# The exact pass over flagged heads: a list of flagged heads walked by position, in place of bit masks tested batch by batch and head by head

### Which function is being tuned?

```python
xn = layernorm(x)
q, k, v = heads(xn @ Wq + bq), heads(xn @ Wk + bk), heads(xn @ Wv + bv)   # 16 heads of 8
scores = einsum('bhqd,bhkd->bhqk', q/|q|, k/|k|) / (sigmoid(mean(xn) @ Wt + bt) + 0.5)
vals, idx = top_k(scores, 64)                   # of 256
attn = zeros.at[idx].set(softmax(vals))
out  = (attn @ v) @ Wo + bo
gate = sigmoid(xn @ Wg + bg)
y = x + gate*out + (1 - gate)*xn + xn @ sign(Wf).T
```

### What was edited?

The marks become a list. `flag_rows` adds its four marks into `bad_unit`, and matmuls sum it with one unit (batch and head) on each partition, 128 units in each of 4 columns; a lower-triangular matrix of ones gives each flagged unit its place in the list, a comparison with the row 0..511 makes one-hot rows, and a last matmul with the units' numbers lays out the list. GpSimd makes the tables. All this stands in step B + 3 of the pipeline, where `flag_rows` stood at group 6 before; `flag_bits` in the last step is gone.

The exact pass walks the list's positions by nested loops of 2, 4, 4, 4 and 4, skipping a subtree that begins behind the list's end. Batch and head are register values, so the unit's code stands once. Each unit does what `prepare`, `head` and `finish` did. Scores are copied out of PSUM by ScalarE in place of VectorE; the next unit's q and k are loaded as soon as the scores are taken; the batch's other loads come behind them; the values of one head alone are summed, behind the rounds; and the attention is written back to DRAM after each unit.

```diff
-        def exact_pass(eng, prepare, head, finish):
-            with eng.Fori(0, B // H) as j:
-                batches = eng.value_load(batch_bits[:, bass.ds(j, 1)], ...)
-                with eng.Fori(0, H) as k:
-                    with eng.If(((batches >> k) & 1) > 0):
-                        b = j * H + k
-                        heads = eng.value_load(head_bits[:, bass.ds(b, 1)], ...)
-                        prepare(b)
-                        for h in range(H):
-                            with eng.If(((heads >> h) & 1) > 0):
-                                head(b, h)
-                        finish(b)
+        def exact_pass(eng, unit):
+            n = eng.value_load(n_units, min_val=0, max_val=B * H)
+            def level(k, base):
+                stride = math.prod(FANS[k + 1:])              # FANS = (2, 4, 4, 4, 4)
+                with eng.Fori(0, FANS[k]) as j:
+                    p = eng.snap(base + j * stride, min_val=0, max_val=B * H - 1)
+                    with eng.If((n - p) > 0):
+                        if k + 1 < len(FANS):
+                            level(k + 1, p)
+                        else:
+                            u = eng.value_load(unit_list[:, bass.ds(p, 1)], ...)
+                            unit(eng.snap((u & (B * H - H)) >> 4, ...), eng.snap(u & (H - 1), ...))
+            level(0, 0)
...
 SyncE
+            def unit(b, h):
+                taken(sp, "used", 1)
+                ... k_stack and 3 q_stack loads, by bass.ds(h, 1) ...
                 taken(sp, "free", 1)
+                taken(sp, "saved", 16)
                 ... v_parts, attn, base_r, gate_r, xn_r loads ...
-            def head(b, h):
-                taken(sp, "used", 1)
-                ... k_stack and 3 q_stack loads ...
...
 TensorE, step B + 3
+                    if static(i) and i == B + 3 and g == 3:
+                        pe.wait_ge(s_flags, 4)
+                        for c in range(NU):                    # NU = 4
+                            for t in range(T):
+                                mm = pe.matmul(p_cnt[:, c:c + 1], bad_unit[...], one_bf[:, :], ...)
+                    if static(i) and i == B + 3 and g == 4:
+                        pe.wait_ge(s_flags, 7)
+                        pe.wait_ge(s_tables, 5)
+                        ... 1 + 3 + 4 matmuls: places, number of units ...
+                    if static(i) and i == B + 3 and g == 6:
+                        pe.wait_ge(s_flags, 10 + NU)
+                        pe.wait_ge(s_tables, 6)
+                        for c in range(NU):
+                            mm = pe.matmul(p_cnt[0:1, 0:B * H], unit_id[:, c:c + 1], listed[c], ...)
...
 ScalarE
+            def unit(b, h):
                 act.copy(scale_now[:, :], escale_r[:, bass.ds(b, 1)]).then_inc(x_sems["scale"], 1)
                 taken(act, "scale", 1)
-            def head(b, h):
-                taken(act, "copied", 1)
+                taken(act, "score", T)
+                act.sem_inc(x_sems["used"], 1)
+                for t in range(T):
+                    act.copy(probs[:, 0, t, :], x_score[t]).then_inc(rounds[t], 1)
                 ... exp, copies of the transposed weights, attnT ...
+                act.dma_start(attn_dram[b], attn[...]).then_inc(x_sems["saved"], 16)
                 taken(act, "res", 1)
                 act.dma_start(out_v[b], res[:, :, :]).then_inc(x_sems["out"], 16)
...
 VectorE
-            def prepare(b):
-                taken(dve, "load", 16 * N_LOAD)
-                ... values of all 16 heads ...
-            def head(b, h):
-                taken(dve, "score", T)
-                for t in range(T):
-                    dve.tensor_copy(probs[:, 0, t, :], x_score[t]).then_inc(rounds[t], 1)
...
+            def unit(b, h):
                 ... eight rounds of max and match_replace, the kept weights ...
+                taken(dve, "load", 16 * N_LOAD)
+                ... values of head h ...
                 taken(dve, "av", 1)
                 ... attn of the head, then res as before ...
```

More of the change, by code:

```diff
@@ L15 @@
+import math
 from contextlib import ExitStack
@@ L66 @@
 STEPS = 8
+NU = B * H // P
 SLOT = {"c3": 1, "t": 0, "c0": 0, "x": 2, "f": 1, "c1": 2, "c2": 0, "v": 2}
 TURN = (7, 3)
+FANS = (2, 4, 4, 4, 4)
 def static(i):
@@ L152, in build @@
         eight = sb("eight", [P, 2, 8])
-        bit_value = sb("bit_value", [1, H])
         eight_i = sb("eight_i", [P, 2, 8], I32)
@@ L316, in build @@
         s_t0 = csig("s_t0", lambda i: 2 * on("front", prev(i)))
-        s_bias, s_brow, s_kept, s_flags, s_bits = sem("s_bias"), sem("s_brow"), sem("s_kept"), sem("s_flags"), sem("s_bits")
+        s_bias, s_brow, s_kept, s_flags, s_tables = sem("s_bias"), sem("s_brow"), sem("s_kept"), sem("s_flags"), sem("s_tables")
         s_aTc = csig("s_aTc", back())
@@ L323, in build @@
         s_pchain = sem("s_pchain")
-        head_bits = mask_a[0][0:1].rearrange("p a t s -> p (a t s)").bitcast(I32)[:, 0:B]
-        batch_bits = mask_a[1][0:1].rearrange("p a t s -> p (a t s)").bitcast(I32)[:, 0:B // H]
+        dead = lambda m: m[:, :, :, :].rearrange("p a t s -> p (a t s)")
+        place = dead(mask_a[0]).bitcast(F32)
+        place_i = dead(mask_a[1]).bitcast(I32)
+        unit_list = dead(mask_a[1])[0:1].bitcast(I32)
+        tri_f = dead(mask_a[2]).bitcast(F32)[:, 0:P]
+        tri = dead(mask_a[2])[:, 2 * P:3 * P]
+        unit_i = dead(mask_a[2]).bitcast(I32)[:, 192:196]
+        unit_f = dead(mask_a[2]).bitcast(F32)[:, 196:200]
+        unit_id = dead(mask_a[2]).bitcast(F16)[:, 400:404]
+        flag_f = dead(mask_a[2]).bitcast(F32)[:, 204:208]
+        flag_b = dead(mask_a[2])[:, 416:420]
+        rank = dead(mask_a[2]).bitcast(F32)[:, 212:216]
+        n_units = dead(mask_a[2])[0:1].bitcast(I32)[:, 216:217]
+        listed = [dead(mask_d[c // 2]).bitcast(F16)[:, (c % 2) * B * H:(c % 2 + 1) * B * H] for c in range(NU)]
         bad_left = qkvg[:, :, :].rearrange("p t c -> p (t c)").bitcast(BF16)[:, 0:2 * B * T * HH]
         bad_tie = qkvg[:, :, :].rearrange("p t c -> p (t c)").bitcast(BF16)[:, 2 * B * T * HH:4 * B * T * HH]
[L331 to L336, removed]
+        bad_unit = bad_tie
         bias_low = qkvg[:, :, :].rearrange("p t c -> p (t c)")[:, 0:5 * D]
@@ L340, in build @@
         x_sems = {n: sem(f"x_{n}") for n in (
-            "load", "free", "stack", "used", "scale", "score", "copied", "exp", "probs", "prT", "prTc", "av", "attn", "aT", "aTc", "y", "res", "out", "round0", "round1", "chain")}
+            "load", "free", "stack", "used", "saved", "scale", "score", "exp", "probs", "values", "prT", "prTc", "av", "attn", "aT", "aTc", "y",
+            "res", "out", "round0", "round1", "chain")}
         s_done = sem("s_done")
         s_go = {n: sem(f"s_go_{n}") for n in ("sp", "pe", "act", "dve")}
-        values_x = qkvg[:, :, :].rearrange("p t c -> p (t c)")[:, 0:T * H * (DH + 1)].rearrange("p (t h d) -> p t h d", t=T, h=H)
+        values_x = qkvg[:, :, :].rearrange("p t c -> p (t c)")[:, 0:T * (DH + 1)].rearrange("p (t d) -> p t d", t=T)
         x_tr = slot[0][:, 0:512]
@@ L456, in taken @@
             eng.sem_clear(x_sems[name])
-        def exact_pass(eng, prepare, head, finish):
-            with eng.Fori(0, B // H) as j:
-                batches = eng.value_load(batch_bits[:, bass.ds(j, 1)], min_val=0, max_val=2 ** H - 1)
-                with eng.Fori(0, H) as k:
-                    with eng.If(((batches >> k) & 1) > 0):
-                        b = j * H + k
-                        heads = eng.value_load(head_bits[:, bass.ds(b, 1)], min_val=0, max_val=2 ** H - 1)
-                        prepare(b)
-                        for h in range(H):
-                            with eng.If(((heads >> h) & 1) > 0):
-                                head(b, h)
-                        finish(b)
+        def exact_pass(eng, unit):
[8 more added lines that the diff above has]
+                        else:
+                            u = eng.value_load(unit_list[:, bass.ds(p, 1)], min_val=0, max_val=B * H - 1)
+                            unit(eng.snap((u & (B * H - H)) >> 4, min_val=0, max_val=B - 1), eng.snap(u & (H - 1), min_val=0, max_val=H - 1))
+            level(0, 0)
         block = ctx.enter_context(nc.Block())
@@ L555, in _ @@
             sp.sem_inc(x_sems["used"], 1)
+            sp.sem_inc(x_sems["saved"], 16)
             sp.sem_inc(x_sems["out"], 16)
-            def prepare(b):
+            def unit(b, h):
+                taken(sp, "used", 1)
+                sp.dma_start(k_stack[0:STACK, 0:S],
+                             parts_dram[b][1:2, :, :, bass.ds(h, 1)].rearrange("c p d h s -> (c h) (p d) s").broadcast_to([PARTS, PARTS * DH, S])
+                             ).then_inc(x_sems["stack"], 16)
+                for a in range(PARTS):
+                    sp.dma_start(q_stack[a * PARTS * DH:(a + 1) * PARTS * DH, 0:S],
```

(128 more changed lines are left out.)

### What did one profiled run look like?

One profiled execution on the slowest core, in us unless ns is written; L12 is line 12 of the kernel. 1 busy time (PEld: TensorE's weight loads), 2 busy tenths in 40 slices (PEclk: granted clock), 3 DMA queues, 4 the chain that ended last, 5 costly groups with the idle time before them and its releaser, 6 DMA issues. The chain is left out here.

```text
span 2111.8 us, 70963 instructions
## 1 busy us (share of the span) xinstructions
PE 1595.6 (76%) x21931; PEld 1248.0 (59%) x21932; DVE 1678.8 (79%) x3821; ACT 1522.7 (72%) x2190; POOL 1520.0 (72%) x4121
## 2 busy tenths in 40 slices
PE   2367889988888998989999999999988877650111
PEld 1245677776666777767777777777677765530010
DVE  5313799999999999999999999999999988872333
ACT  2356788888888888888888888888888976450000
POOL 5565788888888888888888888888888878720000
PEclk9856999999999999999999999999999998655555
DMA  1211111111111111111111111111111000000000
GB/s 36 77 57 53 55 48 52 51 51 51 51 51 51 51 51 51 51 50 50 50 50 51 50 50 50 50 50 50 50 50 55 29 12 8 7 11 21 20 19 23
DMA packets 86571, 92.11 MB, mean 44 GB/s; under 512 B 7008, under 2 KB 81824, under 8 KB 81824
## 3 DMA queue, kind: packets, MB, share of 16 engines
q1 hardware_dynamic: 85344, 90.02, 12.3%
q10 hardware_dynamic: 1088, 0.52, 0.1%
HBM read 45.95 MB, written 40.63 MB: 41 GB/s over the span
## 5 line engine op out<-in xcount | busy, mean ns | idle before, releaser
L618 PE MATMUL slot<-q_stack,k_stack 128*128 (+1 forms) x5120 | 817.8, 291 | 192.5 <-DVE mask_d L1169 127.8
L833 ACT ACTIVATE mask_a<-slot 128x1024 bf16<-128x1024 f32 x768 | 763.4, 1024 | 111.3 <-PE slot L618 98.8
L618 PEld LDWEIGHTS slot<-q_stack,k_stack 128*128 (+1 forms) x5120 | 485.0, 100 | 419.9 <-issue 179.6
L1127 DVE MAX8 top<-p_sel 128x8 f32<-128x256 f32 x1024 | 387.1, 418 | 46.4 <-issue 42.3
L1169 DVE TENSOR_SCALAR mask_d<-slot 128x1024 bf16<-128x1024 f32 x256 | 310.8, 1214 | 62.5 <-PE slot L618 60.7
L649 PE MATMUL p_sel<-k_stack,q_stack 128*128 (+1 forms) x1024 | 267.6, 285 | 26.4 <-DVE top L1127 21.9
L652 PE MATMUL p_sel<-neg_ident,mask_d 128*128 128x128 bf16 x2048 | 269.2, 227 | 0.0
L629 PE MATMUL p_cnt<-half_bf,mask_a 128*128 128x1 bf16 x6144 | 232.3, 164 | 14.8 <-ACT mask_a L833 14.0
L629 PEld LDWEIGHTS p_cnt<-half_bf,mask_a 128*128 128x128 bf16 x6144 | 216.8, 97 | 27.3 <-ACT mask_a L833 15.7
L652 PEld LDWEIGHTS p_sel<-neg_ident,mask_d 128*128 128x128 bf16 x2048 | 207.0, 101 | 16.9
L669 PE MATMUL slot<-v_parts,p_hi 128*128 (+1 forms) x2048 | 159.3, 178 | 32.2 <-DVE p_lo L1186 16.9
(11 more groups left out here) (243 smaller groups left out, 3254.4 us busy)
## 6 DMA issues: line engine op xcount, KB each, us to landing
k_stack<-parts_scratch SPq DMA_DIRECT2D x32, 576.0 KB
q_stack<-parts_scratch SPq DMA_DIRECT2D x96, 192.0 KB
parts_scratch<-parts SPq DMA_DIRECT2D x64, 192.0 KB, 2.0
value_scratch<-v_parts SPq DMA_DIRECT2D x32, 200.0 KB, 2.2
q_stack<-thrT SPq DMA_DIRECT2D x320, 12.0 KB
x_in<-in_L_attn_x SPq DMA_DIRECT2D x32, 128.0 KB, 2.2
base_scratch<-base_r SPq DMA_DIRECT2D x32, 128.0 KB, 1.9
gate_scratch<-gate_r SPq DMA_DIRECT2D x32, 128.0 KB, 1.7
```

The lines of the kernel that those rows point to most:

```text
L618: mm = pe.matmul(slot[SLOT[st]][:, hh * 512 + kt * S:hh * 512 + (kt + 1) * S], operand(k_stack, st, h, kt * P, P), operand(q_stack, st, h, ...
L833: act.activation(mask_a[j][:, :, :, :].rearrange("p a t s -> p (a t s)"), slot[SLOT[C[j]]][:, :], ACT.Sign).then_inc(s_mask[j].sem, 1)
L1127: ins = dve.max(top8[gp // 4][:, qt, hp, :], p_sel[:, qt * S:(qt + 1) * S])
```

### How long did it take before?

| | |
|---|---|
| median time | 2118.09 us |
| profiled execution: own time, span | 2114.05 us, 2111.8 us |
| busy: PE, PEld, DVE, ACT, POOL | 76%, 59%, 79%, 72%, 72% |
| end of the pipeline, VectorE's first instruction behind it | 1905.35 us |
| heads worked in the exact pass (x8 transposes of `probs` into `slot`, 2 a head), batches finished | 4, 4 |
| granted TensorE clock from 1903 us on | 0.50 |

### What was predicted before the run?

The prediction took VectorE's stepping over unflagged heads to bound the exact pass. Four units of 25 us from 1918 us end near 2018 us; 4 to 15 us behind them give a span of 2022 to 2033; forecast 2036 us, range 2020 to 2058.

### Faster or slower?

Faster: a run takes 4.5% less time than it did.

The changed kernel takes 2023.04 us (median of 4 runs, 2020.38 to 2025.90) against 2117.1 us before (4 runs); the ratio is 0.9551, with a 95% interval of 0.9524 to 0.9577. The profiled execution took 2020.38 us, its span is 2018.4 us.

What follows compares the result with a forecast made beforehand.

Steps and rivals of the forecast that it cites:

- The time: Whole kernel: 2036 us forecast, range 2020 to 2058, faster by over 0.5% with chance 0.96.
- The span's own sum: Whole span: four units end near 2018 us, plus 4 to 15 us behind them, so 2022 to 2033 us.
- A unit takes 25 us in place of 44 to 49: Exact pass, each flagged unit: rounds, attention, projection and result, and ScalarE's turn take 25 us in place of 44 to 49.
- The rounds, the head's attention and the projection: Within a unit: 12.5 us of rounds, 3.6 us to the head's attention, 5 us for projection and result.
- ScalarE's turn from one unit to the next: Between units: some 4 us for ScalarE to loop, load its unit and copy the scores.
- The first load some 7 us behind the pipeline's end, where it was 25: Start of the exact pass: first load some 7 us after 1905 us, where 25 us passed before.
- Ten skipped subtrees and the last write, 4 to 15 us: Behind the four units: the last output's write and ten skipped subtrees on every engine take 4 to 15 us.
- The list's making up to 4 us, partly paid by 3.4 us of bit-mask work: Step B + 3: VectorE operations and TensorE waits cost up to 4 us, partly paid by 3.4 us of bit-mask work removed.
- VectorE's stepping over the code of unflagged heads bounds the pass: Exact pass before the change: VectorE stepping over the code of fifteen unflagged heads was read as what bounds it.
- the 30.9 us ahead of three copies: Exact pass before the change: 30.9 us of waits before the copies, put down to VectorE's stepping.
- the 24.0 us ahead of three results: Exact pass before the change: 24.0 us and more before the results, put down to VectorE's stepping.
- Loads of q and k go off the path: Exact pass: loads of q and k go out during the rounds before, off the path; no separate size given.

### Why was the prediction right, and where its reasoning was not?

The main cause of the 94 us is the walk: the engines no longer step through the tests of unflagged heads and batches between two pieces of work. With the list and its walk but the old order of loads the kernel took 2050.6 us, 66 us less than before; with sixteen tests per list entry put back into the changed kernel, and all else as changed, it took 2073.1 us, 50 us more than the changed kernel's 2023.0. The loads' new order is the second part: with the old order put back into the changed kernel, and with it VectorE's copy of the scores and the early sum of the values, the kernel took 27.5 us more than the changed one. But the changed kernel's unit, put into the old walk with its heads written out, won nothing (2115.0 us against 2116.7).

Point by point:

- *The time.* Forecast were 2036 us and a range of 2020 to 2058; measured were 2023.0, near the lower end. The span's own sum, 2022 to 2033 us, held less well: it is 2018.4.
- *A unit takes 25 us in place of 44 to 49.* It takes 23.2. The rounds, the head's attention and the projection came as priced; ScalarE's turn from one unit to the next was put at 4 us and takes some 2.7 us, from the output write at 1940.22 us to the rounds at 1942.90 us. That term of 4 us, and the 7 us to the first load below, were estimates for which no row was named, and both came out too large.
- *The first load some 7 us behind the pipeline's end, where it was 25.* It comes after 4.0 us. The descent through five levels cost SyncE about 1.5 us.
- *Ten skipped subtrees and the last write, 4 to 15 us.* 8.6 us, against 3.5 before.
- *The list's making up to 4 us, partly paid by 3.4 us of bit-mask work.* It costs 3.7 us in step B + 3, but the bit masks gave back 0.6 us only: they had stood beside TensorE's last projection, which VectorE then waited for by just 0.74 us.
- *VectorE's stepping over the code of unflagged heads bounds the pass.* This is the step that failed. VectorE did step: ahead of its copy in the second unit the trace has thirteen tests in 13 us. But the prediction put down to it all of the 30.9 us ahead of three copies and of the 24.0 us ahead of three results. Of the 30.9 us, 18.8 lie behind the moment from which the copy could start (0.75 us behind the start of the score matmuls, as in two other runs). Of the 24.0 us, 9.5 are the projection itself (3.2 us a unit, as in the changed kernel), 7.9 are TensorE's, which came late to the attention, and 6.6 are VectorE's, all in the third unit:

```profile
2009.66 0.69 PE L796 MATMUL slot<-ident,attn 128*128 128x128 f32 x2 [2.16 <-issue]
...
2052.22 0.69 PE L796 MATMUL slot<-ident,attn 128*128 128x128 f32 x2 [6.38 <-issue]
...
2061.84 0.42 DVE L1252 TENSOR_TENSOR res<-slot,xn_r 128x256 f32<-128x256 f32 x1 [15.37 <-DMA out<-res]
```

In the second unit the result began at 2012.69 us, 3.0 us behind TensorE's transposes, which is what the changed kernel takes too (1958.79 to 1961.82 us); in the third it began 9.6 us behind them. So more than one engine stepped, and which came last changed from wait to wait. With the heads in a loop VectorE's copy started 0.75 us behind the start of the score matmuls in the second unit, and the kernel was still at 2102.0 us, because SyncE, testing heads, asked for q and k 8.9 us behind the unit's last other load, and TensorE tested heads for 11.7 us before it transposed another unit's attention. It was also not code alone: that loop cut the code fetched in the pass from 0.46 to 0.03 MB and won 14.7 us.
- *Why the sum held all the same.* It added up the work of a unit with no stepping on any engine, so it did not use the claim that VectorE was the last. The list takes the tests from all four engines at once; that the measured time lies near the forecast does not bear out the reading of VectorE.
- *Loads of q and k go off the path.* They do, and the prediction gave that no price. In the kernel before, the loads had the scores ready 13 us behind the unit before, and VectorE came 7 us after that; so removing VectorE's stepping alone could win no more than those 7 us there and what followed the head. The two effects overlapped: the walk alone won 66 us, and the whole 94 needed both.

What is left: sixteen tests put back cost 50 us and the old order put back 27.5 us, together less than 94. With the sixteen tests put back the list's quick start stays in place: the first load left 10.1 us behind the pipeline's end in that kernel, against 24.8 us before. The 14.7 us between are put down to the empty batches' tests, which take SyncE 12.4 us in the trace before (1909.3 to 1921.7 us), and the entry to the first flagged one; that is a reading of the traces, and no run isolated it.

### What carries over to other kernels?

When several engines walk the same control flow on their own and meet at semaphores, count the steps of each between two pieces of work: removing the one that shows as last uncovers the next. What a better order of loads is worth depends on the walk that it stands in: the same new unit won nothing with the heads written out sixteen times, 18.2 us with the heads tested in a loop (2102.0 to 2083.9 us), and its order alone was worth 27.5 us behind the list. Make the list of the work once, where engines have slack, and let the walk find nothing but work; what making it costs is read from the step it stands in. An edit that brings nothing by itself can be worth its full price behind another, so parts are best undone from the changed kernel as well as added to the old one.

### What did the runs show of the hardware?

An iteration that finds nothing to do is not free. In the chain of waits of the kernel before, SyncE steps over an empty batch every 0.82 us; the instruction queue moved nothing from 1911.5 to 1921 us, so this is the price without a fetch (start us, us, what):

```profile
1918.85 0.21 issue
...
1919.15 0.04 SPq L462
...
1919.67 0.21 issue
...
1919.97 0.04 SPq L462
```

The price differs by engine and by loop: with the heads in a loop a test took 0.64 us on SyncE and 0.95 us on TensorE. The list's ten skips behind the last unit stand in the trace of the changed kernel too: VectorE's tests run from 2010.0 to 2017.8 us, some 0.86 us apart, and fill the tail of 8.6 us.

Code that is skipped costs by its length as well. The same unit, the same masks and the same loads took 2115.0 us with the head's code written out sixteen times and 2083.9 us in a loop; the instruction queue moved 0.78 and 0.03 MB in the pass, and with the code written out VectorE stood up to 37.3 us between two units. In the kernel before, with the old unit written out, VectorE's tests ahead of the copy at 1990.77 us come in pairs 0.35 us apart, with 2.0 to 2.2 us from one pair to the next, and in each such gap the instruction queue moved one packet of 8 KB. The Trainium skill, "Runtime: NRT & Kernel Launch", section "Instruction fetch mechanics", says that a taken branch to a target outside the small window of loaded code makes the engine fetch it by DMA before it goes on; these runs agree in kind, by the bytes and by the 31 us. The same section of the Trainium skill adds that kernels prefer full unrolling where possible; here, where each written-out body stands behind a test and fifteen of sixteen are skipped, the written-out form was the slower one by those 31 us.
